# A graph layer's weight product moved from before the adjacency product to after it

## The chip, the cores and the metric

The kernel runs on one core of a Trainium2 chip. The metric is the device time of one launch in microseconds (us). One execution was taken with the hardware profiler; its rows are what this document reads.

## The reference

Two stages act on `x` (4096 rows of 128 numbers, fp32). The first is a graph layer, the second a mixture of 64 experts of which each row takes two. `_layernorm` has no learned scale or shift: it subtracts a row's mean and divides by its standard deviation.

```python
def _L0_gnn_ref(x, adj_matrix, W, b):
    h = jnp.einsum('nd,ed->ne', x, W) + b
    return jnp.matmul(adj_matrix, h)
...
x = x + _L0_gnn_ref(_layernorm(x, axis=-1), adj, L0_gnn_W, L0_gnn_b)
x = x + _L0_ffn_ref(_layernorm(x, axis=-1)[None], L0_ffn_Wr, L0_ffn_br, L0_ffn_W1, L0_ffn_b1, L0_ffn_W2, L0_ffn_b2)[0]
```

The adjacency matrix is a dense 4096 x 4096 fp32 array (67 MB), by far the largest input. The second stage computes 64 router logits per row, takes the two largest, and adds the two experts' two-layer outputs (128 to 256 to 128, ReLU between), weighted by a softmax over the two logits. The change lies wholly in the first stage.

## The kernel before

The order of all work is written out by hand, per engine, with semaphores. `x` is held in SBUF as 32 tiles of 128 rows (`x_sb`).

**The adjacency product.** The output is made in chunks of 512 nodes: seven whole chunks and two half chunks. For a chunk, TensorE multiplies 32 stationary tiles of `h_sb` (128 nodes by 128 features) with 32 moving tiles of the transposed adjacency (128 by 512) and adds them up in one PSUM bank (`acc`), so that the result stands transposed, features by nodes. In fp32 each such product is two records in the trace. The adjacency comes in slots of four tiles (1 MiB, `adj_sb` has eight slots, so one whole chunk): SyncE (SP) issues the loads, and a slot of the next chunk is loaded when TensorE has used that of the current one (`adj_used`, L246). Beside the loads of chunks 1 to 3, SP also writes zeros into the table of dispatched rows in HBM: eight transfers of 1040 KiB (L255), on which GpSimd's first scatter waits (L321).

**Making h.** Before chunk 0, VectorE normalises `x` in eight groups of four tiles (`normalise`, L446: statistics, a root by ScalarE, a reciprocal, and L463 that writes the normalised tile). TensorE transposes each tile (L741), ScalarE copies it out of PSUM (L358), TensorE multiplies it with the weight (L729), and VectorE adds the bias for four tiles at once and writes `h_sb` (`finish_h`, L481). TensorE's loop at L721 runs these three kinds of work in a fixed order: in each round it takes the weight product of tile c - 2, the adjacency product of tile c - 8 (L736, chunk 0) and the transpose of tile c.

**Behind each chunk.** ScalarE copies the bank to `agg_t` (L367), TensorE transposes it back in 128-column pieces (`back`, L744 to L748: four for a whole chunk, two for a half chunk), VectorE adds it to `x` (L521), and normalisation, routing and ranking of these rows follow. TensorE does these pieces between the slots of the next chunk; those of the last whole chunk and of the half chunks come in `tail_chunk` (L807) and after it.

**SP's order at the start**: `x` groups 0 to 7, with the constants behind group 0 and the weight and the bias (broadcast to 128 partitions) behind group 1; then the eight slots of chunk 0 (L236), then the router's weight, bias and `b2` (L237 to L241), then the slots of chunk 1. All of these stand in one hardware queue. `h_sb` is later used again for the experts' outputs and for some of their weights.

Of the kernel before, what the change touches and what calls it, by code (L numbers as in the profile page):

```python
# [17 lines left out]
P = 128  # L18
N = 4096
D = 128  # L20
# [5 lines left out]
TILES = N // P  # L26
# [3 lines left out]
TAIL = TPC // 2  # L30
# [4 lines left out]
GROUP = 4  # L35
N_AHEAD = 2
G_LAG = 2 * GROUP
BLOCKS = (N * K + E * (P - 1)) // P + 1
# [30 lines left out]

def gnn_moe(nc, x, adj_t, adj_tail, w_t, b, w_router, b_router, w_experts, b2, consts, out):  # L70
    F32, BF16 = mybir.dt.float32, mybir.dt.bfloat16
# [6 lines left out]
    with ExitStack() as ctx:  # L78
        def sb(name, shape, dt=F32):
            return ctx.enter_context(nc.sbuf_tensor(name, shape, dt))  # L80
# [4 lines left out]
        def sem(name):  # L85
# [12 lines left out]
        wt = sb("wt", [P, D])  # L98
        b_bc = sb("b_bc", [P, D])
        wr = sb("wr", [P, E])  # L100
# [4 lines left out]
        x_sb = sb("x_sb", [P, TILES, D])  # L105
        h_sb = sb("h_sb", [P, TILES, D])
        adj_sb = sb("adj_sb", [P, SLOTS, CPS, CHUNK])
        xn_t = sb("xn_t", [P, 2, P])
        h_stats = sb("h_stats", [P, TILES, 6])
# [56 lines left out]
        hid_t = sb("hid_t", [P, 2, HID // P, P])  # L166
        y_sb = h_sb
        y_to = sb("y_to", [P, YRING], U32)
# [7 lines left out]
            (adj_flat[:, 0:adj_half], i) for i in range(in_adj)] + [(zeros[:, :], i) for i in range(in_zeros)] + [  # L176
            (h_sb[:, YRING:TILES, :].rearrange("p t d -> p (t d)"), i) for i in range(in_h)]
        assert len(homes) == TURN
# [11 lines left out]
        agg_ps, xlnt_ps, logit_ps, rank_ps, expert_ps = bank[0:5]  # L190
        h_ps = bank[4:6]
        combt_ps, bias_banks = acc[0], (acc[1], bank[5])
# [6 lines left out]
        b2_zeroed, zeros_set, rows_zeroed = sem("b2_zeroed"), sem("zeros_set"), sem("rows_zeroed")  # L199
        h_step, h_var, h_sqrt, xn_ready = sem("h_step"), sem("h_var"), sem("h_sqrt"), sem("xn_ready")  # L200
        xnt_done, xnt_copied, h_done, h_ready = sem("xnt_done"), sem("xnt_copied"), sem("h_done"), sem("h_ready")
        agg_copied, agg_back = sem("agg_copied"), sem("agg_back")
# [22 lines left out]
        def _(sp):  # L225
            xv = x.rearrange("(t p) d -> p t d", p=P)
            for g in range(TILES // GROUP):
                sp.dma_start(x_sb[:, g * GROUP:(g + 1) * GROUP, :], xv[:, g * GROUP:(g + 1) * GROUP, :]).then_inc(x_in[g], 16)  # L228
                if g == 0:
                    sp.dma_start(cst[:, :], consts).then_inc(consts_in, 16)  # L230
                if g == 1:
                    sp.dma_start(wt[:, :], w_t).then_inc(gnn_w_in, 16)
                    sp.dma_start(b_bc[:, :], b.rearrange("(o d) -> o d", o=1).to_broadcast([P, D])).then_inc(gnn_w_in, 16)

            for s in range(SLOTS):
                sp.dma_start(adj_sb[:, s, :, :], adj_t[0, :, s * CPS:(s + 1) * CPS, :]).then_inc(adj_in[s], 16)  # L236
            sp.dma_start(wr[:, :], w_router).then_inc(router_w_in, 16)  # L237
# [105 lines left out]
        def _(act):  # L343
# [7 lines left out]
            act.activation(early_root[:, :], eps[:, :], ACT.Sqrt)  # L351
            for g in range(N_AHEAD):
                root(g)
            for c in range(TILES):
                act.wait_ge(xnt_done, c + 1)
                if c >= 2:
                    act.wait_ge(h_done, c - 1)
                act.copy(xn_t[:, c % 2, :], bank[c % 2][:, 0:P]).then_inc(xnt_copied, 1)  # L358
                if c % GROUP == GROUP - 1 and c // GROUP + N_AHEAD < TILES // GROUP:
                    root(c // GROUP + N_AHEAD)  # L360

# [71 lines left out]
        def _(dve):  # L433
# [12 lines left out]
            def normalise(g):  # L446
                tiles = range(g * GROUP, (g + 1) * GROUP)
                dve.wait_ge(x_in[g], 16)
                for c in tiles:
                    last = dve.bn_stats(h_stats[:, c, :], x_sb[:, c, :])  # L450
                step(last)
                settled()
                for c in tiles:
                    last = dve.bn_aggr(h_mv[:, c, :], h_stats[:, c, :])
                last.then_inc(h_var, 1)
                if g == 0:
                    small_work()
                dve.wait_ge(h_sqrt, g + 1)
                gs = slice(g * GROUP, (g + 1) * GROUP)
                step(dve.reciprocal(h_rstd[:, gs], h_sd[:, gs]))  # L460
                settled()
                for c in tiles:
                    dve.tensor_scalar(h_sb[:, c, :], x_sb[:, c, :], h_mv[:, c, 0:1], h_rstd[:, c:c + 1],  # L463
                                      ALU.subtract, ALU.mult).then_inc(xn_ready, 1)

# [10 lines left out]

            def finish_h(g):
                if g == 0:
                    dve.wait_ge(gnn_w_in, 32)
                dve.wait_ge(h_done, (g + 1) * GROUP)  # L480
                dve.tensor_tensor(h_sb[:, g * GROUP:(g + 1) * GROUP, :], h_ps[g % 2][:, :].rearrange("p (q d) -> p q d", d=D),  # L481
                                  b_bc[:, :].rearrange("p (o d) -> p o d", o=1).to_broadcast([P, GROUP, D]),
                                  ALU.add).then_inc(h_ready, 1)

            for g in range(TILES // GROUP + N_AHEAD):
                if g < TILES // GROUP:
                    normalise(g)
                if g == N_AHEAD - 1:
                    from_consts()
                if g >= N_AHEAD:  # L490
                    finish_h(g - N_AHEAD)

# [218 lines left out]
        def _(pe):  # L711
            def accumulate(s, bank_acc):

                for i in range(CPS):
                    c = s * CPS + i
                    last = pe.matmul(bank_acc[:, :], h_sb[:, c, :], adj_sb[:, s, i, :], start=(c == 0), stop=(c == TILES - 1))  # L716
                last.then_inc(adj_used, 1)


            pe.wait_ge(consts_in, 16)  # L720
            for c in range(TILES + G_LAG):  # L721
                if c == 0:
                    pe.wait_ge(gnn_w_in, 32)
                if 2 <= c < TILES + 2:
                    t = c - 2
                    pe.wait_ge(xnt_copied, t + 1)
                    if t % GROUP == 0 and t >= 2 * GROUP:
                        pe.wait_ge(h_ready, t // GROUP - 1)
                    pe.matmul(h_ps[t // GROUP % 2][:, t % GROUP * D:(t % GROUP + 1) * D], xn_t[:, t % 2, :], wt[:, :],  # L729
                              start=True, stop=True).then_inc(h_done, 1)  # L730
                if c >= G_LAG:
                    t = c - G_LAG
                    pe.wait_ge(h_ready, t // GROUP + 1)
                    if t % CPS == 0:
                        pe.wait_ge(adj_in[t // CPS], 16)
                    last = pe.matmul(acc[0][:, :], h_sb[:, t, :], adj_sb[:, t // CPS, t % CPS, :], start=(t == 0), stop=(t == TILES - 1))  # L736
                    if t % CPS == CPS - 1:
                        last.then_inc(adj_used, 1)
                if c < TILES:
                    pe.wait_ge(xn_ready, c + 1)  # L740
                    pe.transpose(bank[c % 2][:, 0:P], h_sb[:, c, :], ident).then_inc(xnt_done, 1)  # L741


            def back(j, tiles):  # L744
                pe.wait_ge(agg_copied, j + 1)
                for q in range(tiles):
                    last = pe.transpose(agg_ps[:, q * P:(q + 1) * P], agg_t[:, q * P:(q + 1) * P], ident)  # L747
                last.then_inc(agg_back, 1)  # L748
# [58 lines left out]
            def tail_chunk(c, tiles_before, places):  # L807
                j = WHOLE + c
                for t in range(TILES):
                    s = c * SLOTS // 2 + t // (2 * CPS)  # L810
                    if t % (2 * CPS) == 0:
                        pe.wait_ge(adj_in[s], 16 * (WHOLE + 1))
                    last = pe.matmul(acc[j % 2][:, 0:TAIL * P], h_sb[:, t, :], tail_sb[:, s, t % (2 * CPS), :],  # L813
                                     start=(t == 0), stop=(t == TILES - 1))
                    if t % (2 * CPS) == 2 * CPS - 1:
                        last.then_inc(adj_used, 1)
                    if t in places:
                        (back, turn_rows, route, count_ranks)[places.index(t)](j - 1, tiles_before)
                    if c == 1 and t == EXPERTS_AT:
                        turn_experts(WHOLE)  # L820
# [110 lines left out]
```

## Time and profile before

| | us |
|---|---|
| runs shown: 469.27, 469.32, 470.36; median | 469.32 |
| span of the profiled execution (its own time is given by the span only) | 468.8 |
| TensorE matmul busy | 409.6 (87%) |
| VectorE busy | 239.3 (51%) |
| GpSimd busy | 191.3 (41%) |
| ScalarE busy | 143.6 (31%) |
| bytes moved | 135.54 MB, mean 289 GB/s |

The span counts from the first to the last instruction of the program; the measured time is longer by what lies around it. A busy share is a mean over stages with different limits. In the adjacency stage TensorE is busy throughout, in the expert stage the limit changes between TensorE, GpSimd's scatters and transfers.

### The profile page before, as it was taken

To read this page: it belongs to the slowest core of one execution; us is meant where nothing else is said; L and a number is where in the kernel's file an instruction comes from. 1 tells how busy PE (TensorE), PEld (TensorE's weight loads), DVE (VectorE), ACT (ScalarE), POOL (GpSimd) and SP (SyncE) were. 2 spreads that over 40 slices of the span, in tenths; PEclk is the share of its full clock that TensorE was granted. 3 is DMA by queue.
4 is the path that set the end of the run, shared out by engine and by line. 5 is a ranking of instruction groups with operands and counts; after the bars stand their busy time and mean duration, and the time that the engine had idled before them with its cause. 6 is when DMAs were issued, how large, how long until landed. Compare 5 with 4: busy or idle time off the path is not lost.

```text
span 468.8 us, 8059 instructions
## 1 busy us (share of the span) xinstructions
PE 409.6 (87%) x2112; PEld 283.1 (60%) x2112; DVE 239.3 (51%) x1081; ACT 143.6 (31%) x379; POOL 191.3 (41%) x198
## 2 busy tenths in 40 slices
PE   3799999999999999999999657999998988879620
PEld 2455444444444544445587535999997878869610
DVE  6572136436365362663676873465564454439521
ACT  3222220131201312012122221466564545526400
POOL 1000000004716024060244412577777777777771
PEclk9899999999999999999999955899999999989955
DMA  7999999999989889788822993799999999935333
GB/s 216 411 380 425 424 371 421 384 383 358 347 322 310 287 298 336 292 303 289 291 103 58 379 352 92 229 333 366 365 363 337 307 305 289 271 103 154 106 91 112
DMA packets 69646, 135.54 MB, mean 289 GB/s; under 512 B 8555, under 2 KB 41863, under 8 KB 60400
## 3 DMA queue, kind: packets, MB, share of 16 engines
q1 hardware_dynamic: 46576, 118.18, 70.7%
q10 hardware_dynamic: 16896, 8.52, 6.9%
q0 software_dynamic: 6144, 8.50, 5.1%
q8 instruction: 12, 0.20, 0.2%
q14 instruction: 18, 0.15, 0.1%
HBM read 116.06 MB, written 23.27 MB: 297 GB/s over the span
## 4 chain that ended last, share of the span: by engine, by line
PE 67%; DMA 12%; DVE 7%; issue 6%; POOL 5%; SPq 2%; POOLq 0%; ACT 0%; DVEq 0%
PE acc L716 35%; DMA pair_out<-h_sb,y_to 8%; PE bank L848 7%; PE bank L858 7%; PE acc L736 6%; POOL pair_out L338 4%; PE acc L813 3%; PE bank L841 2%; PE bank L759 2%; DMA adj_sb<-adj_t 2%; DMA adj_sb<-pair_out 1%; SPq L228 1%; PE bank L729 1%; PE bank L753 1%; PE bank L747 1%
## 5 line engine op out<-in xcount | busy, mean ns | idle before, releaser
L716 PE MATMUL acc<-adj_sb,h_sb 128*128 128x512 f32 x384 | 169.7, 594 | 0.0
L329 POOL DMA_INDIRECT dispatched_rows<-rows_sb,slot_of x64 | 63.7, 995 | 218.5 <-DMA dispatched_rows<-zeros 107.4
L338 POOL DMA_INDIRECT pair_out<-h_sb,y_to x128 | 125.3, 979 | 49.3 <-issue 26.3
L716 PEld LDWEIGHTS acc<-adj_sb,h_sb 128*128 128x128 f32 x384 | 71.1, 190 | 80.4 <-issue 80.4
L684 DVE TENSOR_SCALAR h_sb<-bank,xb 128x128 f32<-128x128 f32 x128 | 44.8, 350 | 43.8 <-PE bank L858 42.0
L415 ACT ACTIVATE hid_t<-bank,adj_sb 128x128 f32<-128x128 f32 x120 | 37.5, 363 | 30.0 <-PE bank L848 28.1
L848 PE MATMUL bank<-xb_t,adj_sb 128*128 128x128 f32 x240 | 37.1, 277 | 1.7 <-DVE xb_t L657 1.4
L657 DVE COPY xb_t<-bank 128x128 f32<-128x128 f32 x128 | 36.2, 283 | 4.7 <-PE bank L841 4.3
L841 PE MATMUL bank<-cst,xb 128*128 128x128 f32 x128 | 35.6, 280 | 1.8 <-DMA xb<-dispatched_rows 1.8
L858 PE MATMUL bank<-adj_sb,hid_t 128*128 128x128 f32 x240 | 37.0, 277 | 0.0
L736 PE MATMUL acc<-adj_sb,h_sb 128*128 128x512 f32 x64 | 33.3, 618 | 2.7 <-DMA adj_sb<-adj_t 2.7
L415 ACT ACTIVATE hid_t<-bank,wb 128x128 f32<-128x128 f32 x80 | 25.0, 363 | 32.1 <-PE bank L848 30.9
L848 PEld LDWEIGHTS bank<-xb_t,adj_sb 128*128 128x128 f32 x240 | 31.5, 191 | 3.1 <-DVE xb_t L657 2.2
L848 PE MATMUL bank<-xb_t,wb 128*128 128x128 f32 x160 | 27.2, 297 | 5.6 <-DVE xb_t L657 5.4
L858 PEld LDWEIGHTS bank<-adj_sb,hid_t 128*128 128x128 f32 x240 | 31.5, 191 | 0.0
L367 ACT COPY agg_t<-acc 128x512 f32<-128x512 f32 (+1 forms) x9 | 4.8, 538 | 86.2 <-PE acc L716 68.6
L540 DVE TENSOR_TENSOR logits<-bank,br_bc 128x256 f32<-128x256 f32 (+1 forms) x9 | 3.6, 395 | 52.0 <-PE bank L759 52.0
L813 PE MATMUL acc<-adj_sb,h_sb 128*128 128x256 f32 x128 | 29.6, 382 | 0.0
L848 PEld LDWEIGHTS bank<-xb_t,wb 128*128 128x128 f32 x160 | 23.2, 209 | 6.9 <-issue 5.4
L858 PE MATMUL bank<-wb,hid_t 128*128 128x128 f32 x160 | 26.6, 292 | 0.0
L813 PEld LDWEIGHTS acc<-adj_sb,h_sb 128*128 128x128 f32 x128 | 23.6, 190 | 3.5 <-issue 0.7
L858 PEld LDWEIGHTS bank<-wb,hid_t 128*128 128x128 f32 x160 | 22.8, 205 | 0.0
(125 smaller groups left out, 487.0 us busy)
## 6 DMA issues: line engine op xcount, KB each, us to landing
adj_sb<-adj_t SPq DMA_DIRECT2D x56, 1024.0 KB, 8.0
adj_sb<-w_experts SPq DMA_DIRECT2D x60, 257.0 KB, 4.5
wb<-w_experts SPq DMA_DIRECT2D x40, 257.0 KB, 4.5
dispatched_rows<-zeros SPq DMA_DIRECT2D x8, 1040.0 KB, 11.1
xb<-dispatched_rows ACTq DMA_DIRECT2D x32, 260.0 KB
adj_sb<-adj_tail SPq DMA_DIRECT2D x8, 1024.0 KB, 5.5
zeros<-w_experts SPq DMA_DIRECT2D x16, 257.0 KB, 4.4
adj_sb<-pair_out SPq DMA_DIRECT2D x16, 256.0 KB, 3.4
```

The lines of the kernel that those rows point to most:

```text
L329: pool.indirect_dma_start(out=rows_dram[:, :], out_offset=bass.IndirectOffsetOnAxis(ap=slot_of[:, k, t:t + 1], axis=0), in_=rows_sb[:, k, ...
L338: pool.indirect_dma_start(out=pair_out[:, :], out_offset=bass.IndirectOffsetOnAxis(ap=y_to[:, m:m + 1], axis=0), in_=y_sb[:, m, :], in_off ...
L415: last_f = act.activation(hid_t[:, m % 2, f, :], bank[2 + m % 2][:, f * P:(f + 1) * P], ACT.Relu, bias=weights(m, WCOLS - HID // P + f, WC ...
L657: dve.tensor_copy(xb_t[:, m % 2, :], bank[m % 2][:, 0:P]).then_inc(xbt_copied, 1)
L684: dve.tensor_scalar(y_sb[:, y, :], bank[4 + m % 2][:, 0:D], xb[:, y // QUAD, y % QUAD, D:D + 1], None, ALU.mult).then_inc(y_ready, 1)
L716: last = pe.matmul(bank_acc[:, :], h_sb[:, c, :], adj_sb[:, s, i, :], start=(c == 0), stop=(c == TILES - 1))
L736: last = pe.matmul(acc[0][:, :], h_sb[:, t, :], adj_sb[:, t // CPS, t % CPS, :], start=(t == 0), stop=(t == TILES - 1))
L759: last = pe.matmul(logit_ps[:, q * E:(q + 1) * E], xln_t[:, q * P:(q + 1) * P], wr[:, :], start=True, stop=True)
L813: last = pe.matmul(acc[j % 2][:, 0:TAIL * P], h_sb[:, t, :], tail_sb[:, s, t % (2 * CPS), :], start=(t == 0), stop=(t == TILES - 1))
L841: pe.transpose(bank[m % 2][:, 0:P], xb[:, q, m % QUAD, 0:D], ident).then_inc(xbt_done, 1)
L848: last = pe.matmul(bank[2 + m % 2][:, f * P:(f + 1) * P], weights(m, f * P, (f + 1) * P), xb_t[:, m % 2, :], start=True, stop=True)
L858: last = pe.matmul(bank[4 + m % 2][:, 0:D], hid_t[:, m % 2, f, :], weights(m, HID + f * D, HID + (f + 1) * D), start=(f == 0), stop=(f == ...
```

## The change

Since (A (z W^T + b)) = (A [z, 1]) [W^T; b], the adjacency is multiplied with the normalised tiles themselves, and the weight product is made on the result. To find room for the column of ones within 128 features, the last feature is left out: a normalised row sums to zero, so its last feature is minus the sum of the others, and subtracting the weight's last column from the other 127 accounts for it. `z_sb` holds 127 normalised features and a one; `proj` holds 127 rows of weight minus last column, and the bias as its last row.

- TensorE's 32 transposes (L741) and 32 weight products (L729), ScalarE's 32 copies (L358) and VectorE's 8 bias additions (L481) go.
- `back` multiplies with `proj` where it transposed with the identity: as many products as there were transposes.
- L463 writes 127 columns; one memset writes the ones; one VectorE subtraction makes `proj`, and TensorE waits for it behind chunk 0 (`proj_ready`).
- ScalarE computes all eight roots one after another.
- SP issues `x` group g and slot g in turn; the constants, the weight, its last column (broadcast) and the bias (one row of 512 B) come behind all of them, ahead of the router's loads.

```diff
             for g in range(TILES // GROUP):
                 sp.dma_start(x_sb[:, g * GROUP:(g + 1) * GROUP, :], xv[:, g * GROUP:(g + 1) * GROUP, :]).then_inc(x_in[g], 16)
-                if g == 0:
-                    sp.dma_start(cst[:, :], consts).then_inc(consts_in, 16)
-                if g == 1:
-                    sp.dma_start(wt[:, :], w_t).then_inc(gnn_w_in, 16)
-                    sp.dma_start(b_bc[:, :], b.rearrange("(o d) -> o d", o=1).to_broadcast([P, D])).then_inc(gnn_w_in, 16)
-
-            for s in range(SLOTS):
-                sp.dma_start(adj_sb[:, s, :, :], adj_t[0, :, s * CPS:(s + 1) * CPS, :]).then_inc(adj_in[s], 16)
+                sp.dma_start(adj_sb[:, g, :, :], adj_t[0, :, g * CPS:(g + 1) * CPS, :]).then_inc(adj_in[g], 16)
+            sp.dma_start(cst[:, :], consts).then_inc(consts_in, 16)
+            sp.dma_start(wt[:, :], w_t).then_inc(gnn_w_in, 16)
+            sp.dma_start(last_bc[:, :], w_last.rearrange("(o d) -> o d", o=1).to_broadcast([P, D])).then_inc(gnn_w_in, 16)
+            sp.dma_start(proj[D - 1:D, :], b.rearrange("(o d) -> o d", o=1)).then_inc(gnn_w_in, 16)
...
-                    dve.tensor_scalar(h_sb[:, c, :], x_sb[:, c, :], h_mv[:, c, 0:1], h_rstd[:, c:c + 1],
-                                      ALU.subtract, ALU.mult).then_inc(xn_ready, 1)
+                    dve.tensor_scalar(z_sb[:, c, 0:D - 1], x_sb[:, c, 0:D - 1], h_mv[:, c, 0:1], h_rstd[:, c:c + 1],
+                                      ALU.subtract, ALU.mult).then_inc(z_ready, 1)
...
+            def make_proj():
+                dve.wait_ge(gnn_w_in, 3 * 16)
+                dve.tensor_tensor(proj[0:D - 1, :], wt[0:D - 1, :], last_bc[0:D - 1, :], ALU.subtract).then_inc(proj_ready, 1)
+
+            dve.memset(z_sb[:, :, D - 1:D], 1.0).then_inc(z_ready, 1)
+            for g in range(TILES // GROUP):
+                normalise(g)
+            from_consts()
+            make_proj()
...
+            for c in range(TILES):
+                pe.wait_ge(z_ready, c + 2)
+                if c % CPS == 0:
+                    pe.wait_ge(adj_in[c // CPS], 16)
+                last = pe.matmul(acc[0][:, :], z_sb[:, c, :], adj_sb[:, c // CPS, c % CPS, :], start=(c == 0), stop=(c == TILES - 1))
+                if c % CPS == CPS - 1:
+                    last.then_inc(adj_used, 1)
+            pe.wait_ge(proj_ready, 1)
...
                 for q in range(tiles):
-                    last = pe.transpose(agg_ps[:, q * P:(q + 1) * P], agg_t[:, q * P:(q + 1) * P], ident)
+                    last = pe.matmul(agg_ps[:, q * P:(q + 1) * P], agg_t[:, q * P:(q + 1) * P], proj[:, :], start=True, stop=True)
```

## Rows read from the trace of the kernel before

**Rows 1.** The page: the span, and the chain's shares by engine and by line.
```profile
span 468.8 us, 8059 instructions
...
PE 67%; DMA 12%; DVE 7%; issue 6%; POOL 5%; SPq 2%; POOLq 0%; ACT 0%; DVEq 0%
PE acc L716 35%; DMA pair_out<-h_sb,y_to 8%; PE bank L848 7%; PE bank L858 7%; PE acc L736 6%; POOL pair_out L338 4%; PE acc L813 3%; PE bank L841 2%; PE bank L759 2%; DMA adj_sb<-adj_t 2%; DMA adj_sb<-pair_out 1%; SPq L228 1%; PE bank L729 1%; PE bank L753 1%; PE bank L747 1%
```

**Rows 2.** Chain that ended last, 0 to 17 us: start us, us, what.
```profile
0.73 0.44 SPq L228
...
8.72 7.25 DMA adj_sb<-adj_t
```

**Rows 3.** The same chain, 16 to 54 us: chunk 0.
```profile
16.10 1.87 PE acc L736 x2
...
20.41 0.86 PE acc L736 x2
21.27 0.11 PE bank L741
21.38 0.22 PE bank L729 x2
...
47.75 6.01 PE acc L736 x14
```

**Rows 4.** The same chain, 50 to 95 us: chunk 1 and the next one's start.
```profile
53.76 3.43 PE acc L716 x8
57.19 0.44 PE bank L747 x4
...
86.92 0.44 PE bank L747 x4
```

**Rows 5.** The same chain, 228 to 296 us: the half chunks.
```profile
233.43 0.45 PE bank L747 x4
...
250.23 0.22 PE bank L747 x2
...
267.34 0.16 DVE expert_of L626
```

**Rows 6.** TensorE's timeline, 3 to 14 and 265 to 270 us.
```profile
11.32 0.42 PE L741 MATMUL bank<-cst,h_sb 128*128 128x128 f32 x1
...
265.79 0.44 PE L747 MATMUL bank<-cst,agg_t 128*128 128x128 f32 x2 [0.46 <-ACT agg_t L367]
```

**Rows 7.** Stretches: busy time by engine, granted clock, DMA share, GB/s.
```profile
2.00:8.00 6.00, 0.08 (x1) 0.11 (x2) 4.16 (x30) 0.58 (x4) 0.80 (x1) 1.00 0.83 230
8.00:10.00 2.00, 1.86 (x8) 1.43 (x8) 1.71 (x9) 0.94 (x4) 0.00 (x0) 1.00 1.06 309
...
16.00:20.00 4.00, 3.90 (x8) 1.85 (x9) 1.54 (x6) 0.27 (x1) 0.00 (x0) 0.57 1.00 418
20.00:30.00 10.00, 10.00 (x45) 5.77 (x44) 5.64 (x27) 2.74 (x11) 0.00 (x0) 1.00 1.01 426
...
36.00:60.00 24.00, 24.00 (x81) 12.12 (x80) 5.31 (x19) 5.81 (x15) 0.00 (x0) 1.00 1.01 424
...
110.00:130.00 20.00, 20.00 (x60) 9.81 (x59) 8.40 (x44) 5.07 (x7) 15.21 (x16) 1.00 0.97 340
```

**Rows 8.** Line L228 (x groups): issue to landing.
```profile
DMA to landing us min/median/max: 2.9/5.6/6.6
```

**Rows 9.** Line L236 (slots of chunk 0): issue to landing.
```profile
DMA to landing us min/median/max: 7.2/14.4/20.4
```

**Rows 10.** Line L247 (slots of chunks 1 to 6): issue to landing.
```profile
DMA to landing us min/median/max: 4.6/7.7/15.2
```

**Rows 11.** VectorE's timeline, 6.6 to 9.8 us: group 1.
```profile
6.62 0.86 DVE L450 BATCH_NORM_STATS2 h_stats<-x_sb 128x6 f32<-128x128 f32 x4
...
8.47 1.12 DVE L463 TENSOR_SCALAR h_sb<-x_sb,h_mv,h_rstd 128x128 f32<-128x128 f32 x4
```

**Rows 12.** Waits: who waited for whom, us in total, times, longest.
```profile
POOL dispatched_rows L329 <- DVE slot_of L603: 94.0, 7, 19.6
```

More of the change, by code:

```diff
@@ L35 @@
 GROUP = 4
-N_AHEAD = 2
-G_LAG = 2 * GROUP
 BLOCKS = (N * K + E * (P - 1)) // P + 1
@@ L67, with gnn_moe @@
 assert BLOCKS == 128 and BLOCKS % TURN == 0 and TURNS == LATE
-def gnn_moe(nc, x, adj_t, adj_tail, w_t, b, w_router, b_router, w_experts, b2, consts, out):
+def gnn_moe(nc, x, adj_t, adj_tail, w_t, w_last, b, w_router, b_router, w_experts, b2, consts, out):
     F32, BF16 = mybir.dt.float32, mybir.dt.bfloat16
@@ L98, in gnn_moe @@
         wt = sb("wt", [P, D])
-        b_bc = sb("b_bc", [P, D])
+        last_bc = sb("last_bc", [P, D])
+        proj = sb("proj", [P, D])
         wr = sb("wr", [P, E])
@@ L105, in gnn_moe @@
         x_sb = sb("x_sb", [P, TILES, D])
-        h_sb = sb("h_sb", [P, TILES, D])
+        z_sb = sb("z_sb", [P, TILES, D])
         adj_sb = sb("adj_sb", [P, SLOTS, CPS, CHUNK])
-        xn_t = sb("xn_t", [P, 2, P])
         h_stats = sb("h_stats", [P, TILES, 6])
@@ L166, in gnn_moe @@
         hid_t = sb("hid_t", [P, 2, HID // P, P])
-        y_sb = h_sb
+        y_sb = z_sb
         y_to = sb("y_to", [P, YRING], U32)
@@ L176, in gnn_moe @@
             (adj_flat[:, 0:adj_half], i) for i in range(in_adj)] + [(zeros[:, :], i) for i in range(in_zeros)] + [
-            (h_sb[:, YRING:TILES, :].rearrange("p t d -> p (t d)"), i) for i in range(in_h)]
+            (z_sb[:, YRING:TILES, :].rearrange("p t d -> p (t d)"), i) for i in range(in_h)]
         assert len(homes) == TURN
@@ L190, in gnn_moe @@
         agg_ps, xlnt_ps, logit_ps, rank_ps, expert_ps = bank[0:5]
-        h_ps = bank[4:6]
         combt_ps, bias_banks = acc[0], (acc[1], bank[5])
@@ L199, in gnn_moe @@
         b2_zeroed, zeros_set, rows_zeroed = sem("b2_zeroed"), sem("zeros_set"), sem("rows_zeroed")
-        h_step, h_var, h_sqrt, xn_ready = sem("h_step"), sem("h_var"), sem("h_sqrt"), sem("xn_ready")
-        xnt_done, xnt_copied, h_done, h_ready = sem("xnt_done"), sem("xnt_copied"), sem("h_done"), sem("h_ready")
+        h_step, h_var, h_sqrt, z_ready = sem("h_step"), sem("h_var"), sem("h_sqrt"), sem("z_ready")
+        proj_ready = sem("proj_ready")
         agg_copied, agg_back = sem("agg_copied"), sem("agg_back")
@@ L351, in _ @@
             act.activation(early_root[:, :], eps[:, :], ACT.Sqrt)
-            for g in range(N_AHEAD):
+            for g in range(TILES // GROUP):
                 root(g)
[L354 to L360, printed above, removed]
             def chunk(j, par, first, tiles):
@@ L475, in from_consts @@
                     "p (k t) -> p k t", k=K)).then_inc(small_ready, 1)
[L477 to L491, printed above, removed]
+            def make_proj():
+                dve.wait_ge(gnn_w_in, 3 * 16)
+                dve.tensor_tensor(proj[0:D - 1, :], wt[0:D - 1, :], last_bc[0:D - 1, :], ALU.subtract).then_inc(proj_ready, 1)
+            dve.memset(z_sb[:, :, D - 1:D], 1.0).then_inc(z_ready, 1)
+            for g in range(TILES // GROUP):
+                normalise(g)
+            from_consts()
+            make_proj()
             dve.wait_ge(router_w_in, 4 * 16)
@@ L715, in accumulate @@
                     c = s * CPS + i
-                    last = pe.matmul(bank_acc[:, :], h_sb[:, c, :], adj_sb[:, s, i, :], start=(c == 0), stop=(c == TILES - 1))
+                    last = pe.matmul(bank_acc[:, :], z_sb[:, c, :], adj_sb[:, s, i, :], start=(c == 0), stop=(c == TILES - 1))
                 last.then_inc(adj_used, 1)
[L720 to L741, printed above, removed]
+            for c in range(TILES):
[6 more added lines that the diff above has]
+            pe.wait_ge(proj_ready, 1)
             def back(j, tiles):
@@ L812, in tail_chunk @@
                         pe.wait_ge(adj_in[s], 16 * (WHOLE + 1))
-                    last = pe.matmul(acc[j % 2][:, 0:TAIL * P], h_sb[:, t, :], tail_sb[:, s, t % (2 * CPS), :],
+                    last = pe.matmul(acc[j % 2][:, 0:TAIL * P], z_sb[:, t, :], tail_sb[:, s, t % (2 * CPS), :],
                                      start=(t == 0), stop=(t == TILES - 1))
@@ L919 @@
     ins = {
-        "x": x, "adj_t": adj_t, "adj_tail": adj_tail, "w_t": np.asarray(L0_gnn_W).T, "b": L0_gnn_b, "w_router": L0_ffn_Wr,
+        "x": x, "adj_t": adj_t, "adj_tail": adj_tail, "w_t": np.asarray(L0_gnn_W).T, "w_last": np.asarray(L0_gnn_W)[:, D - 1], "b": L0_gnn_b, "w_router": L0_ffn_Wr,
         "b_router": L0_ffn_br, "w_experts": np.concatenate([w1, w2, b1], axis=2), "b2": L0_ffn_b2, "consts": consts,
```

## The prediction

> **What bounds the kernel now.** I read the page first for the split of the chain of waits: 67% of it is TensorE work, and the adjacency product (L716, L736, L813) has 44% of the whole span [rows 1]. Then the chain in order of time, at its start, since the change lies there. Up to 16.10 us it runs through SP's issues of x and the landing of the first adjacency slot, issued at 8.72 us and 7.25 us on its way [rows 2]. From 16.10 to 53.76 us it is TensorE without a gap: chunk 0 [rows 3, 4]. The reader is to see the rhythm there: adjacency product 0.86, transpose 0.11, weight product 0.22, together 1.19 us per tile, and at the end seven tiles alone in 6.01 us, 0.86 each [rows 3]. After 53.76 us the chain stays with TensorE, and successive returns (`back`) start 29.73 us apart, 57.19 and 86.92 [rows 4], so neither transfers nor VectorE hold it up there. Last the stretches, for clock and transfers: from 20 us on the clock is at its upper level (1.00, 2.4 GHz) and the transfers move 424 to 426 GB/s at a full share; at 16 to 20 us the clock is mostly at the lower level (0.57 in the mean, 1.2 GHz near it) after TensorE's pause before 16.10 [rows 7].
>
> So each us that chunk 0 ends earlier moves all that follows, as long as transfers keep up; each us added to a `back` that stands on the chain is paid.
>
> **The change part by part.**
>
> *When chunk 0 starts.* x group 0 is issued at 0.73 and lands 2.9 us later, at 3.6 [rows 2, 8]. VectorE's group takes from 6.62 to 8.47 + 1.12 = 9.59, 2.97 us, with the four last instructions ending it, so the first tile is ready some 2.1 us after landing: 5.8 us [rows 11]. Slot 0 is second in SP's order, issued when the 0.44 us of group 0's issue are over, at 1.2 [rows 2]. The fastest slot of the kernel landed in 4.6 us [rows 10]; ahead of it stand group 0's 256 KiB, 0.262 MB at 309 GB/s = 0.85 us [rows 7]. 1.2 + 4.6 + 0.85 = 6.7 us. Bounds: 5.8 without that delay, 8.4 with the 7.2 us of the fastest slot of chunk 0 [rows 9]. I take 6.7, as slot 0 has only one small transfer ahead.
>
> *How long chunk 0 lasts.* 32 tiles x 0.865 (the seven tiles' 6.01, and slot 0 of chunk 1 with 3.43 for four, give 0.86) = 27.6 us at the upper clock. The first tiles run at the lower one. At 16.10 a pair took 1.87 us for 0.86 later, and the lower level lasted until about 20, 3.9 us after the restart; in TensorE's first stretch one transpose still took 0.42 us at 11.32, where two together take 0.44 at 265.79, though the clock column prints 1.00 there, so 3.4 us after its first work at 7.9 it was still low [rows 3, 6, 7]. Half of such a time is lost. Bounds: 3.4 to 6.5 us low, 1.7 to 3.3 lost; I take 5 us, 2.5 lost. End: 6.7 + 27.6 + 2.5 = 36.8 us against 53.76. **Gain 17.0 us.**
>
> *Whether data keep up with chunk 0.* Each turn in the queue is a group (0.85 us) and a slot (1.05 MB at 426 GB/s = 2.46 us), 3.31 us [rows 7]; TensorE takes 3.46 for four tiles and starts with a loss. From first bytes at 2.0 us the last slot is through at 2.0 + 8 x 3.31 = 28.5, and with 2.1 us (the 4.6 less the 2.46) at most landed by 30.6; TensorE wants it at 33.4. VectorE at 2.97 us per group is faster still. The 127-column form does not stand in the trace; between the same cost and twice the 0.28 us per tile, the group would take 2.97 to 4.1 us. I take the same, as the nearest row (L463 itself) differs by one column; at the upper end group 7 would be ready at 3.6 + 8 x 4.1 = 36.4, and the end moves to about 38. The memset of ones runs before x arrives; ScalarE's removed copies lie beside TensorE's work; the eight bias additions likewise.
>
> *The new wait and what is moved behind.* The constants, weight, last column, bias row and the router's loads are some 0.45 MB of small pieces behind slot 7; at the 230 GB/s of the x stretch 2 us, so through at 30.5, landed at about 32.6. VectorE then copies two constants and makes `proj`, under 1 us: 33.6 against TensorE's arrival at 36.8, a cover of 3 us. If they come later than that, all of TensorE's queue (chunk 1's slots and returns) waits as long; below nothing it can't be. SP's loads of chunk 1 stand behind them: slot 0 through at 30.5 + 2.46, landed by 35.1, needed at 36.8. This is the tightest place, 1.7 us. From there a chunk with three zero transfers is 8.39 + 3.19 = 11.58 MB, 27.3 us at 424 GB/s [rows 7], against TensorE's 29.73 + 0.44: the lead grows. SP's own issues are not late, as slot 0 of chunk 0 is used by about 12 us, long before the queue is empty. GpSimd's scatters wait for the last zeros, which move with the chunks; it still waits 94 us for VectorE's slots afterwards [rows 12].
>
> *The dearer return.* Four transposes cost 4 x 0.11 = 0.44; four products in place of them cost 4 x 0.22 = 0.88 by the weight product of the same shape [rows 3, 4]. Bounds for a return: no more than before (if the weight loads set the pace), and 4 x 0.42 - 0.44 = 1.2 us more (if none overlapped, by the transpose that took 0.42 by itself) [rows 6]. I take 0.44 more, since L729 is this shape between the same neighbours. Seven whole chunks (the last at 233.43, followed on the chain by VectorE): 3.1 us. First half chunk, 2 x 0.11 at 250.23: 0.2 us. The second, at 265.79 for 0.44 us, ends before VectorE's own work at 267.34 + 0.16 lets it take the result; as much again is hidden [rows 5, 6]. **Loss 3.3 us.**
>
> *Sum.* 17.0 - 3.3 = 13.7 us off a span of 468.8: 455.1. The page gives no other time for that execution; the median lies 0.5 us above its span, so 455.6 us.
>
> **A rule weighed against rows.** The transfers ran at 424 GB/s from HBM to SBUF for 24 us on end, zeros included [rows 7]. The Trainium skill ("DMA: Bandwidth & Descriptors", section "Where 436 GB/s comes from") says that for transfers between HBM and SBUF the HBM side binds, at about 358 GB/s for a core. The trace disagrees in this stretch, and the sum goes by the row. By the page's figure, an estimate, chunk 0's last slot and each of the chunks 1 and 2 would come too late for TensorE, and the kernel would take about 462 us; the first rival has the same mechanism with a row's rate.
>
> **The rivals.**
>
> *A. Transfers set the pace up to chunk 3.* For it: at 110 to 130 us 340 GB/s stand at a share of 0.97 [rows 7]; TensorE will ask for the same bytes 14 us sooner. Against it: scatters ran then, and while slots and zeros alone were moved 424 GB/s were reached. At 340: chunk 0 through at 2.0 + 10.49/0.340 = 32.9, small loads 34.9, chunks 1 and 2 at 34.1 us each 103.1, chunk 3 (10.5 MB) 134; TensorE done 2.1 + 3.5 us later, 139.6, against 36.8 + 3 x 30.17 = 127.3. Loss 12.3: 468 us. With a mean between the two rates, about 461.
>
> *B. The gain is given back.* Some later stage keeps a time of its own, for instance GpSimd's scatters, which can't start before the zeros have landed. Then about 469. Against it: 94 us of waiting for VectorE behind them [rows 12], and the chain shows TensorE and VectorE up to 279 us.
>
> *C. Slower: TensorE runs chunk 0 at the lower clock.* Chunk 0 is now paced near its transfers (3.31 against 3.46 us), and waits for slots would hold the clock low. Each tile at the lower level costs 0.86 us; the gain is gone at 13.7/0.86 = 16 tiles beyond those counted, 19 of 32. All 32: end at 6.7 + 55.2 = 61.9, 25.1 later than forecast: 481 us. For it: 0.57 at 16 to 20 us, after a pause [rows 7]. Against it: at the lower level a slot takes 6.9 us and is never short of data, and the clock rose under this same loop after 3.9 us.
>
> **How the numbers follow.** Forecast 0.84, A 0.09, B 0.03, C 0.04. Predicted 455.6. The forecast's own bounds: start -0.9 to +1.7, clock +-0.8, returns -3.1 to +5.6, transfers a little late +2, later stages +-1; as they don't come together, 452.5 to 459.5. I stretch the upper end to 461, half of A. What can be told from no change here is 0.3%, 1.4 us. Faster 0.92 (the forecast and most of A), same 0.04, slower 0.04.
>
> **What would show it.** In the trace after: the first L736-like product at 6 to 8 us; chunk 0's last near 37; an even 0.86 per tile after the first few; successive returns 30.2 us apart with 0.88 us each on the chain; no DMA entry in the chain between 8 and 230 us; about 13.7 us between the two traces at every later milestone. Wrong would be: a DMA step before a slot of chunks 0 to 3 (A), a shift that shrinks behind 130 us (B), clock under 1.00 beyond 14 us (C), or a wait for `proj` at 37 us.

## The result and the profile after

456.24 us (median of 4 runs, 455.33 to 457.69) against 469.76 us: a ratio of 0.9718, 95% interval 0.9696 to 0.9741. The forecast was 455.6 us, range 452.5 to 461.0. The profiled execution has a span of 454.7 us, 14.1 us under that of before, and took 456.6 us: 1.9 us lie around the span here, and 1.8 to 2.6 us in the later runs, not the 0.5 us that the prediction took from a median and a span of two different executions.

The page of the changed kernel: its span, and the group of the new line of chunk 0. In the changed kernel's lines L706 is chunk 0's product, L698 that of the later whole chunks, L715 the return with `proj`, L451 VectorE's normalised tile.

```profile
span 454.7 us, 7856 instructions
...
L706 PE MATMUL acc<-adj_sb,z_sb 128*128 128x512 f32 x64 | 30.3, 637 | 6.6 <-DVE z_sb L451 6.6
```

Its chain of waits from 0 to 60 us (start us, us, what), against [rows 2 to 4]:

```profile
0.73 2.80 DMA x_sb<-x
...
5.51 1.12 DVE z_sb L451 x4
...
6.63 30.26 PE acc L706 x64
36.89 3.43 PE acc L698 x8
40.33 0.89 PE bank L715 x8
```

Chunk 0 is one unbroken piece of TensorE, 6.63 to 36.89 us, where it was 16.10 to 53.76. Further along the same chain, against the returns of [rows 4, 5]:

```profile
70.51 0.89 PE bank L715 x8
...
100.69 0.89 PE bank L715 x8
```
```profile
219.29 0.91 PE bank L715 x8
...
236.54 0.45 PE bank L715 x4
...
253.84 0.44 DVE x_sb L503
```

Returns are 30.18 us apart (70.51 - 40.33) for 29.73, each 0.89 for 0.44. The shift between the two traces is 16.9 us at the end of chunk 0 (53.76 - 36.89), 14.1 at the start of the seventh return (233.43 - 219.29), 13.7 at the start of the first half chunk's return (250.23 - 236.54) and 13.5 at its end (0.45 us for 0.22). It is 13.7 again when VectorE takes the last half chunk (267.53 - 253.84), since one VectorE step in between took 0.09 us for 0.32. In the kernel before, then in the changed one:

```profile
260.54 0.32 DVE exp L564
...
267.53 0.44 DVE x_sb L521
```
```profile
247.08 0.09 DVE exp L546
```

The expert stage adds the other 0.4 of the span's 14.1.

Two stretches of the changed kernel, before and after 11.8 us (columns as in [rows 7]: the stretch and its length; busy time and number of records of TensorE, its weight loads, VectorE, ScalarE and GpSimd; clock, DMA share, GB/s):

```profile
6.60:11.70 5.10, 5.07 (x6) 2.18 (x7) 3.30 (x18) 0.30 (x1) 0.00 (x0) 1.00 1.04 407
11.80:20.00 8.20, 8.20 (x21) 3.62 (x20) 5.88 (x33) 0.89 (x3) 0.00 (x0) 1.00 1.06 382
```

Of the same products there are 6 records in 5.1 us in the first stretch and 21 in 8.2 us in the second (a product is two records): half the pace, so the lower level (1.2 GHz), though the clock column prints 1.00 in both. The trace has no record of the clock before its rise there, and the column's 1.00 ahead of it is no evidence; the pace of the products is.

### The profile page after: what moved, and what is told of

It is laid out like the page before. It is cut to its first block, busy times and chain, and to the rows that moved or that the text cites. A ratio compares the mean times of both kernels' runs of the same rounds, so it can differ in the third digit from the quotient of the medians.

```text
span 454.7 us, 7856 instructions
## 1 busy us (share of the span) xinstructions
PE 398.7 (88%) x2048; PEld 274.3 (60%) x2048; DVE 235.0 (52%) x1075; ACT 135.9 (30%) x347; POOL 191.6 (42%) x198
## 4 chain that ended last, share of the span: by engine, by line
PE 70%; DMA 12%; DVE 8%; POOL 4%; issue 4%; ACT 0%; POOLq 0%; DVEq 0%; SPq 0%; ACTq 0%
PE acc L698 36%; PE bank L816 9%; DMA pair_out<-z_sb,y_to 8%; PE bank L826 8%; PE acc L706 7%; POOL pair_out L333 4%; PE acc L781 3%; PE bank L809 2%; PE bank L727 2%; DMA adj_sb<-pair_out 2%; PE bank L715 1%; PE bank L721 1%; DVE z_sb L666 1%; PE bank L735 1%; DMA xb<-dispatched_rows 1%
## 5 line engine op out<-in xcount | busy, mean ns | idle before, releaser
L698 PE MATMUL acc<-adj_sb,z_sb 128*128 128x512 f32 x384 | 169.7, 594 | 0.0
L333 POOL DMA_INDIRECT pair_out<-z_sb,y_to x128 | 125.5, 981 | 49.0 <-issue 29.6
L698 PEld LDWEIGHTS acc<-adj_sb,z_sb 128*128 128x128 f32 x384 | 71.1, 190 | 80.4 <-issue 80.4
L666 DVE TENSOR_SCALAR z_sb<-bank,xb 128x128 f32<-128x128 f32 x128 | 44.6, 349 | 41.8 <-PE bank L826 40.8
L706 PE MATMUL acc<-adj_sb,z_sb 128*128 128x512 f32 x64 | 30.3, 637 | 6.6 <-DVE z_sb L451 6.6
L781 PE MATMUL acc<-adj_sb,z_sb 128*128 128x256 f32 x128 | 29.6, 382 | 0.0
L706 PEld LDWEIGHTS acc<-adj_sb,z_sb 128*128 128x128 f32 x64 | 13.0, 205 | 23.0 <-issue 14.3
L781 PEld LDWEIGHTS acc<-adj_sb,z_sb 128*128 128x128 f32 x128 | 23.6, 190 | 3.5 <-issue 0.7
```

What stands on the lines that cost most here:

```text
L333: pool.indirect_dma_start(out=pair_out[:, :], out_offset=bass.IndirectOffsetOnAxis(ap=y_to[:, m:m + 1], axis=0), in_=y_sb[:, m, :], in_off ...
L666: dve.tensor_scalar(y_sb[:, y, :], bank[4 + m % 2][:, 0:D], xb[:, y // QUAD, y % QUAD, D:D + 1], None, ALU.mult).then_inc(y_ready, 1)
L698: last = pe.matmul(bank_acc[:, :], z_sb[:, c, :], adj_sb[:, s, i, :], start=(c == 0), stop=(c == TILES - 1))
L706: last = pe.matmul(acc[0][:, :], z_sb[:, c, :], adj_sb[:, c // CPS, c % CPS, :], start=(c == 0), stop=(c == TILES - 1))
L781: last = pe.matmul(acc[j % 2][:, 0:TAIL * P], z_sb[:, t, :], tail_sb[:, s, t % (2 * CPS), :], start=(t == 0), stop=(t == TILES - 1))
```

## The experiments

**1. The load order alone**, in the kernel before.

```diff
                     sp.dma_start(b_bc[:, :], ...).then_inc(gnn_w_in, 16)
-            for s in range(SLOTS):
-                sp.dma_start(adj_sb[:, s, :, :], adj_t[0, :, s * CPS:(s + 1) * CPS, :]).then_inc(adj_in[s], 16)
+                sp.dma_start(adj_sb[:, g, :, :], adj_t[0, :, g * CPS:(g + 1) * CPS, :]).then_inc(adj_in[g], 16)
```

> The kernel before, with x groups and slots of chunk 0 issued in turn (the constants still behind group 0, the weight and the bias behind group 1). Theory (the two halves of the change need each other): VectorE makes the first four tiles of h only behind its third group of x, which now lands behind two slots, at about 12 us, so chunk 0's first product starts at 15 to 15.6 us instead of 16.1 and runs at 1.19 us per tile as before; faster by 0.5 to 1.5 us, 468 to 469 us. Rival (the load order makes the early start by itself): first product at 7 to 9 us, 460 to 462 us.

Measured: 472.22 us, 1.0042 of before (1.0023 to 1.0061): slower by 0.4%. Its chain up to 60 us:

```profile
5.00 9.74 DMA x_sb<-x
...
18.75 1.58 PE acc L734 x2
...
49.19 6.01 PE acc L734 x14
55.20 3.43 PE acc L714 x8
```

The theory forecast 0.5 to 1.5 us less, and that missed in its sign; what stands is that the load order makes no early start by itself. The third group of x landed at 14.74 (5.00 + 9.74), not 12 (it had the constants, the weight, the bias and two slots ahead), so chunk 0's first product came at 18.75, 2.6 us later than before, and chunk 0 ended 1.4 us later, 55.20 for 53.76. With the weight product ahead of the adjacency product this load order is a loss.

**2. The products alone**: the changed kernel with the load order of before.

```diff
             for g in range(TILES // GROUP):
                 sp.dma_start(x_sb[...], xv[...]).then_inc(x_in[g], 16)
-                sp.dma_start(adj_sb[:, g, :, :], adj_t[0, :, g * CPS:(g + 1) * CPS, :]).then_inc(adj_in[g], 16)
...
+            for s in range(SLOTS):
+                sp.dma_start(adj_sb[:, s, :, :], adj_t[0, :, s * CPS:(s + 1) * CPS, :]).then_inc(adj_in[s], 16)
```

> The changed kernel, with the load order of before (all x groups, the constants behind group 0, the weight, its last column and the bias behind group 1, then the eight slots). Theory: the first product waits for slot 0 as before, 16.0 us, then chunk 0 takes 27.6 us and 2.6 for the low clock, as in the changed kernel: end at 46.3 instead of 36.9, span 464.1, 465.6 us; faster than before by 4 us (7.4 in chunk 0, less 3.3 for the returns). Rival (the products' going is worth nothing by itself, and only the order counts): 469 to 473 us, the returns' price showing.

Measured: 465.72 us, 0.989 of before (0.9858 to 0.9922). Its chain:

```profile
7.82 7.17 DMA adj_sb<-adj_t
14.99 0.14 issue
15.13 30.33 PE acc L709 x64
45.46 3.43 PE acc L701 x8
```

The time is the theory's to 0.1 us, in part by luck: slot 0 landed at 14.99, so chunk 0 started 0.9 us sooner than the 16.0 of the theory and ended at 45.46 for 46.3, and later stages and what lies around the span took that back. Chunk 0 lasts 30.33 us, as in the changed kernel (30.26), for 37.66 before (53.76 - 16.10); it starts at slot 0's landing, late behind x. So the two halves are +1.5 us (order, 472.22 against 470.74 in that call) and -5.0 us (products) by themselves, and -13.5 us together: the order's gain is to be had only when VectorE's normalised tile can be multiplied at once.

**3. The return by transpose**, so that the dearer return is taken away (this kernel leaves out the weight product and the bias).

```diff
-                    last = pe.matmul(agg_ps[:, q * P:(q + 1) * P], agg_t[:, q * P:(q + 1) * P], proj[:, :], start=True, stop=True)
+                    last = pe.transpose(agg_ps[:, q * P:(q + 1) * P], agg_t[:, q * P:(q + 1) * P], ident)
```

> The changed kernel, in which the return transposes with the identity again, so the product with the GNN weight and the bias is left out altogether. Theory: each of seven returns is 0.44 us shorter and that of the first half chunk 0.22: 3.3 us less, span 451.4, 452.9 us; successive returns 29.73 us apart. Rival (the price of a return is hidden or comes from the weight loads): 30.18 apart as in the changed kernel, 456.2 us. The routing sees other numbers, so the expert stage can differ by some us; the span up to the end of the adjacency stage decides.

Measured: 454.22 us, 0.9656 (0.9625 to 0.9687); profiled span 451.6. Its chain from 95 to 175 us:

```profile
100.04 0.44 PE bank L715 x4
...
129.77 0.44 PE bank L715 x4
```

29.73 us apart, 0.44 each, as in the kernel before. The profiled spans differ by 3.1 us (454.7 - 451.6), where 3.3 were expected. The medians differ by 2.0, but the two were taken beside different runs of the kernel before: this one is 16.5 us under its own (470.74), the changed kernel 13.5 under its own (469.76), so 3.0. The expert stage has other routes here.

**4. VectorE's memsets later**, to see whether tiles or slot 0 start chunk 0.

```diff
-                if g == 0:
+                if g == 1:
                     small_work()
```

> The changed kernel, with VectorE's nine memsets moved from group 0 to group 1, so that the first normalised tiles are ready 0.5 us sooner. Theory (slot 0's landing at 6.50 us starts chunk 0): first product at 6.6 us as before, and the trace, which names VectorE as the releaser in the changed kernel, names the slot's DMA. Rival (the normalised tiles start it, as the trace says): first product at 6.0 to 6.2 us, chunk 0 and the span 0.5 us shorter.

One run: 457.7 us. Its chain:

```profile
1.22 6.99 DMA adj_sb<-adj_t
8.21 0.14 issue
8.34 29.59 PE acc L706 x64
```

The chain names the slot, as the theory had it, but for another reason: slot 0 itself landed at 8.21 here, 1.7 us later than in the changed kernel's profile. The edit's own effect can't be read from this run. What settles the releaser is that in each of the six profiles of this load order with whole slots the first product stands 0.13 us behind slot 0's landing, early (6.50, 6.63) or late (8.21, 8.34); in the changed kernel's profile VectorE's fourth tile ended at about the same moment (5.51 + 1.12 = 6.63) and was given the name, though beside the slot the first product waits for the first tile alone (`z_ready`, c + 2).

**The changed kernel again**, on the same chip as the three that follow.

> The changed kernel once more, beside the three others on the same chip: 456 us, 0.972 of the kernel before; first product of chunk 0 at 6.6 us if slot 0 lands at 6.5 us, later by as much as the slot is later (it landed at 8.2 us in one of the runs so far).

Measured: 456.83 us, 0.9704 (0.9674 to 0.9734). This time, with the code unchanged, slot 0 was as late as in experiment 4:

```profile
1.23 7.13 DMA adj_sb<-adj_t
8.36 0.14 issue
8.49 29.56 PE acc L706 x64
```

So moving the memsets was not what delayed the slot.

**5. The clock raised beforehand.**

```diff
+            dve.memset(warm[:, :], 1.0).then_inc(warm_set, 1)
...
+            pe.wait_ge(warm_set, 1)
+            for i in range(12):
+                pe.matmul(bank[0][:, :], warm[:, 0:P], warm[:, :], start=True, stop=True)
```

> The changed kernel, in which TensorE multiplies a tile of ones 12 times (128 by 512, bf16) from about 1.2 to 6.4 us, into a bank that is not read before it is written anew. Theory (2.6 us of chunk 0 go to the low clock, and transfers keep up by just 2.5 us): the granted clock is at its upper level when slot 0 lands, chunk 0 takes 27.6 to 28 us and ends at 34.3 to 34.8 instead of 36.9, with short waits for slots, since these land every 3.45 us; 2.2 to 2.6 us less, about 453.9 us. Rival (the clock column is right where it prints 1.00 before 11.8 us, so nothing is lost there): chunk 0 ends at 36.9, no change. Other rival (transfers have no cover): waits take back all but 1 us.

Measured: 455.05 us (454.66 to 455.38), 0.9678 (0.9658 to 0.9698), profiled span 452.3. TensorE's timeline to 14 us, and the chain from 17 us:

```profile
1.47 4.62 PE L706 MATMUL bank<-warm 128*128 128x512 bf16 x12 [1.47 <-DVE warm L424]
6.69 7.55 PE L711 MATMUL acc<-adj_sb,z_sb 128*128 128x512 f32 x17 [0.60 <-DMA adj_sb<-adj_t]
```
```profile
4.52 12.81 DMA adj_sb<-adj_t
17.33 0.14 issue
17.47 17.41 PE acc L711 x40
34.88 3.50 PE acc L700 x8
38.38 0.89 PE bank L720 x8
...
68.73 0.89 PE bank L720 x8
...
252.06 0.43 DVE x_sb L505
```

Chunk 0 runs at the upper level from its first product (17 records in 7.55 us) and ends at 34.88, 28.2 us after its start, where it took 30.26. This shows 2.1 of the 2.7 us that chunk 0 took beyond 27.6 us (32 tiles at 0.86); the other 0.6 now go to waiting for slots. A slot's landing stands in the chain (17.33): chunk 0 is now at its transfers' pace. The lead is 1.8 us from the second return (68.73 for 70.51) to the last half chunk (252.06 for 253.84). The profiled span is 2.4 us shorter, so 0.6 of that arose in the expert stage. By medians the gain is 1.2 to 1.8 us, under the 2.2 to 2.6 expected; all four runs lie under the changed kernel's lowest of eight (455.33) but one, which is 0.05 above it. By its median it is the fastest that computes everything.

**6. Two more loads of 1 MiB** behind slot 7.

```diff
+            wb_flat = wb[:, :, :].rearrange("p s w -> p (s w)")
+            for i in range(2):
+                sp.dma_start(wb_flat[:, i * CPS * CHUNK:(i + 1) * CPS * CHUNK], adj_t[1, :, i * CPS:(i + 1) * CPS, :].rearrange(
+                    "p c n -> p (c n)")).then_inc(extra_in, 16)
             sp.dma_start(cst[:, :], consts).then_inc(consts_in, 16)
...
+            sp.wait_ge(extra_in, 16 * 2)
             sp.wait_ge(experts_known, 1)
```

> The changed kernel, with two more loads of 1 MiB (to memory that is not yet in use, and not read) behind slot 7 of chunk 0, so that everything behind it lands 4.9 to 5.0 us later. Theory (in the changed kernel the slots of chunk 1 land 2.5 us before TensorE wants them, and the constants well before): TensorE waits 2.5 us for slot 0 of chunk 1, a DMA entry stands in the chain there, and the kernel takes 2.4 to 3 us more, 458.6 to 459.3 us; later chunks win nothing back. Rival A of the prediction (transfers already set the pace): 5 us more, 461 us. Other rival (wide cover): no change.

Measured: 461.13 us, 0.9799 (0.9767 to 0.9831); 4.3 us over the changed kernel on this chip. TensorE's timeline in chunk 1, the chain's next return, then two stretches (columns as above):

```profile
39.34 3.70 PE L703 MATMUL acc<-adj_sb,z_sb 128*128 128x512 f32 x8 [2.68 <-DMA adj_sb<-adj_t]
...
47.82 3.70 PE L703 MATMUL acc<-adj_sb,z_sb 128*128 128x512 f32 x8 [0.45 <-DMA adj_sb<-adj_t]
...
63.85 2.41 PE L703 MATMUL acc<-adj_sb,z_sb 128*128 128x512 f32 x5 [0.30 <-DMA adj_sb<-adj_t]
```
```profile
74.42 0.89 PE bank L720 x8
```
```profile
36.00:39.30 3.30, 0.66 (x2) 0.00 (x0) 0.66 (x3) 1.87 (x2) 0.00 (x0) 1.00 1.02 427
39.40:43.00 3.60, 3.60 (x10) 1.69 (x11) 0.00 (x0) 0.00 (x0) 0.00 (x0) 1.00 1.02 428
```

The first wait is what the theory said: 2.68 us for transfers that come 4.9 us later. The changed kernel's own trace has the cover: slot 0 of chunk 1 was issued at 25.6 us and landed 8.8 us later, at 34.4, 2.5 us before TensorE was through with chunk 0 (36.89).

```profile
L242 SPq DMA_DIRECT2D adj_sb<-adj_t x1: 584/584/584, 25.6 to 25.6; - x1
...
DMA to landing us min/median/max: 8.8/8.8/8.8
```

But two more waits, 0.45 and 0.30, follow within chunk 1, which the theory left out: once the cover is gone, TensorE waits for later slots too. These waits make 3.4 us. In the profiles the return behind chunk 1 stands 3.9 us later (74.42 for 70.51), though chunk 0 had ended 0.2 us sooner, so 4.1 us were lost from there to the return, 0.7 more than the printed waits, spread over the slots of chunk 1; that is nearly the medians' difference. The measured 4.3 lies between the theory's 2.4 to 3 and the rival's 5; a wait of 2.7 us with the rest taken up by cover excludes a chunk 1 that was already paced by transfers.

**7. All at once**: the warm-up, the memsets in group 1, slots of chunk 0 in halves, small loads behind chunk 1's first slot (TensorE's waits for them moved to where they are first used), zeros two per chunk beside chunks 1 to 4.

```diff
-                sp.dma_start(adj_sb[:, g, :, :], adj_t[0, :, g * CPS:(g + 1) * CPS, :]).then_inc(adj_in[g], 16)
+                for h, landed in enumerate((half_in[g], adj_in[g])):
+                    sp.dma_start(adj_sb[:, g, 2 * h:2 * h + 2, :],
+                                 adj_t[0, :, g * CPS + 2 * h:g * CPS + 2 * h + 2, :]).then_inc(landed, 16)
...
+                    if zero_part == 0 and s == 0:
+                        load_small()
-                    if zero_part is not None and s % 2 == 1 and s < 7:
-                        z = zero_part * 3 + s // 2
+                    if zero_part is not None and s in (3, 6):
+                        z = zero_part * 2 + s // 6
```

> The changed kernel with the warm-up, VectorE's memsets moved to group 1, each slot of chunk 0 loaded in two halves (TensorE starts on the first), the constants, weights and router's loads behind the first slot of chunk 1 in place of ahead of it, and the zeros written two per chunk beside chunks 1 to 4 in place of three beside 1 to 3. Theory: first product at 5.4 to 6 us, chunk 0 paced by its transfers (last half at 30.6, then 1.7 us) or by TensorE (27.6 us), end at 33 to 33.6 us, no DMA wait behind it; 3.3 to 3.9 us less than the changed kernel, 452.3 to 453 us. Rival (small loads and zeros were not in the way, so only the warm-up counts): as the warm-up alone.

Measured: 456.21 us, 0.9697 (0.9673 to 0.972): no better than the changed kernel by the time. Its chain, and the start of TensorE's work on chunk 0:

```profile
2.23 6.49 DMA x_sb<-x
...
11.10 24.30 PE acc L721 x56
35.40 3.43 PE acc L708 x8
...
252.34 0.43 DVE x_sb L513
```
```profile
5.96 4.03 PE L721 MATMUL acc<-adj_sb,z_sb 128*128 128x512 f32 x8 [0.25 <-DVE z_sb L461]
```

The first product came early (5.96), but group 1 of x landed at 8.72 behind two halves, and TensorE waited for its tiles until 11.10. Chunk 0 ended at 35.40, half a us behind experiment 5. The theory's end of 33 to 33.6 fell: it had no term for group 1's landing and VectorE's 2.4 us behind it. The lead over the changed kernel's profile is 1.5 us at the end of chunk 0 and still at the last half chunk (252.34 for 253.84), but the span is only 0.8 us shorter (453.9), and in the profiled execution 2.4 us lie around it for 1.9. Why the expert stage lost 0.7 us is not shown; in experiment 5 it gained 0.6.

## Why the prediction was right

*Start of chunk 0.* Forecast 6.7 us by slot 0's landing, found 6.63, with slot 0 at 6.50. The bounds were not idle: the same load landed at 8.2 and 8.4 in two of the other profiles, and chunk 0 ended 1.2 us later there in the changed kernel itself (38.05). That this profile met the forecast to 0.1 us is in part luck.

*Length of chunk 0.* Forecast 27.6 + 2.5, found 30.26, an excess of 2.7. The slow pace stands in the trace up to 11.7 us, 5.1 us after the first product, where the forecast took 5 (for its upper bound of 6.5 the prediction gave no row). Experiment 5 takes 2.1 us of the excess away by raising the clock beforehand; what is left there (28.2 for 27.6) is slots' landings.

*Two sources of the 17 us.* 9.5 us are the earlier start (16.10 to 6.63), 7.4 the shorter chunk (37.66 to 30.26). Experiments 1 and 2 show that the second comes without the first, and the first not without the second.

*Transfers keep up.* Forecast cover 1.7 us at slot 0 of chunk 1, found 2.5; experiment 6 takes it away and TensorE waits. The 127-column form took 1.12 us for four tiles, as L463 had. VectorE had made `proj` at 31.9 us in the trace, 2 us sooner than I reckoned and 5 ahead of need:

```profile
L467 DVE TENSOR_TENSOR proj<-wt,last_bc x1: 292/292/292, 31.6 to 31.6; 127x128 f32<-127x128 f32 x1
```

*The dearer return.* Forecast 0.44 for each of seven and 0.22 once, 3.3 us in all; the traces show 0.45 each and 3.2 for the seven (16.87 less 13.69), and 0.2 at the half chunk, 3.4 in all. The 0.2 came back in VectorE's step further on, so the sum of 13.7 up to the last half chunk is met a little more closely than its terms. Experiment 3 takes the price away: 3.1 us of span.

*Rivals.* A (transfers set the pace): no DMA entry stands in the chain of the changed kernel after chunk 0's start up to 230 us, and 423 and 418 GB/s were moved in these stretches, so the row's 340 did not come:

```profile
90.00:110.00 20.00, 20.00 (x66) 9.69 (x63) 10.54 (x47) 3.24 (x6) 4.93 (x5) 1.00 1.01 423
110.00:130.00 20.00, 20.00 (x67) 9.61 (x66) 11.43 (x55) 3.91 (x6) 13.80 (x15) 1.00 1.02 418
```

The Trainium skill ("DMA: Bandwidth & Descriptors", section "Where 436 GB/s comes from") has the HBM side bind such transfers at about 358 GB/s for a core; the trace disagrees, by the same 423 and 418. A was nearer than its chance tells: with 4.9 us of added transfers the waits came. B (gain given back): the shift is 13.7 us at the last half chunk and 14.1 in the span. C (lower clock through chunk 0): the upper pace stands from 11.8 us on, 5.2 us after the first product.

*What was off.* The 0.5 us around the span, measured 1.9, 1.4 too little. The expert stage was 0.4 us shorter than forecast, and the profiled execution was 0.4 us above the median, so the median's forecast is only 0.6 us low. That it came so near is in part luck, as errors of both signs met.

## What to carry to other kernels

Where a small linear map stands ahead of a long product, moving it behind shortens the long product's start twice: the operands are ready sooner and the engine has no other work in between; but count what the map costs behind it, once per output piece on the path. An early start needs both the operands' chain and the loads in that order; here either alone gave about a third of the gain (5.0 of 13.5 us) or a loss. After such a move ask how many us of cover the transfers have left, since in experiment 5 the next gain on the engine was cut short by them.

## What the runs showed of the hardware

A pause of 2.7 us did not always cost clock: in the kernel before, the lower level followed a pause of 2.69 us (the line below, and 0.57 at 16 to 20 us, [rows 7]), while in experiment 6 TensorE waited 2.68 us, the clock stayed at 1.00 (39.4 to 43 us above) and the products behind it kept the upper pace (8 records in 3.70 us). These runs don't show what makes the difference.

```profile
16.10 1.87 PE L736 MATMUL acc<-adj_sb,h_sb 128*128 128x512 f32 x2 [2.69 <-DMA adj_sb<-adj_t]
```

The first 1 MiB slot landed 5.3 to 5.6 us after its issue in four profiled executions of the same load order and 7.0 to 7.1 in two others, which moves the end of chunk 0 by over 1 us (36.89, and 37.94 and 38.05); its cause stays open.
